# Two attention layers in one unrolled stream, with 64-row scores and no mask matmuls

### What is the reference?

```python
# block 1: H = 16 heads of dh = 8
q = query @ wq + query @ Aq @ Bq * LORA_SCALE
k = query @ wk
v = query @ wv + query @ Av @ Bv * LORA_SCALE
q, k = apply_rope(q), apply_rope(k)                # per head
scores = einsum('bhqd,bhkd->bhqk', q, k) / sqrt(dh)
scores = where(causal, -1e9, scores)
out = softmax(scores) @ v                          # heads joined
x = layernorm(x + out @ wo)
# block 2: ln1, full attention (no mask) over the same 16 heads, then experts
h = layernorm(x) * ln1_w + ln1_b
q, k, v = split(h @ w_qkv)
x = x + (softmax(q @ k.T / sqrt(8)) @ v) @ w_proj
h = layernorm(x) * ln2_w + ln2_b
e = argmax(h @ gate_w + gate_b)                    # one expert of 8 per token
x = layernorm(x_in + (x + gelu(h @ w1[e]) @ w2[e]))  # x_in: output of block 1
```

### What was edited?

Both attentions become one stream of 224 steps (96 causal, 128 full), all unrolled, by layer, batch and group. The closing of the causal attention and the projection of the second one are put between steps, one batch at a time: batch 0 while batch 1 is still in the causal attention, batch 1 while batch 0 is in the full one. The maxima run 13 steps ahead over both layers. A stack has 64 rows, and two heads stand in the two halves of the array; the ninth product of parts and the maxima are in a second pair of tiles (`qe`, `ke`), added by a second matmul. The mask of the maxima is added by VectorE as it reduces, and the mask of the probabilities is set to zero by GpSimd after the exponential. The diff, cut to its core:

```diff
-NIT = B * GROUPS
-MROW = 96
-AHEAD = 6
+PAIRS = 2
+HALF = P // 2
+NG = LAYERS * B * GROUPS
+AHEAD = 5
+STEPS = [(n, *step) for n in range(NG) for step in steps_of(group_of(n)[0] == 0)]
+UNITS = [(n, *unit) for n in range(NG) for unit in units_of(group_of(n)[0] == 0)]
+UPS = 2
+LEAD = KB + AHEAD
+PREPARE = [FIRST[GROUPS * (b + 1)] + 3 for b in range(B)]
+TURN_ATTN, PRODUCT, OUTER, INNER = (quarter_steps(n) for n in (0, 2, 3, 4))
+TURN_HAT, PROJECT_Q, PROJECT_K, PROJECT_V = (quarter_steps(n) for n in (6, 8, 9, 11))
+REST_Q, REST_K, PART3_Q, PART3_K = (quarter_steps(n) for n in (9, 10, 10, 11))
+STORE = {PREPARE[b] + 16: b for b in range(B)}
+LOAD = {FIRST[n - 2] + 1: n for n in range(SLOTS, NG)}
...
+    # GpSimd
+        def mask(s):
+            for pair in range(PAIRS):
+                block_of_pair = probs[:, (2 * s + pair) % PROBS, :, 0:P]
+                pool.wait_ge(exp_done, 2 * s + pair + 1)
+                nc.gpsimd.affine_select(out=block_of_pair, in_=block_of_pair, compare_op=ALU.is_ge, fill=0.0, base=0,
+                                        pattern=[[0, 2], [1, P]], channel_multiplier=-1).then_inc(masked, 1)
+        for s in range(-LEAD, END):
+            if s in TURN_MAXIMA:
+                split(*TURN_MAXIMA[s])
+            if 0 <= s < NS and diagonal[s]:
+                mask(s)
...
+    # TensorE
+        def unit(u):
...
+            claim(("unit", u, 0), ("unit", u, 1))
+            for half in range(2):
+                rows = slice(HALF * half, HALF * half + HALF)
+                to = bank_of(("unit", u, half))
+                nc.tensor.matmul(ring[to][:, 0:w],
+                                 qm[rows, n % SLOTS, qb // QPC, pair, qb % QPC * P:qb % QPC * P + P],
+                                 km[rows, n % SLOTS, pair, ck * CH:ck * CH + w],
+                                 start=True, stop=True).then_inc(bank_made[to], 1)
+        def scores(s, pair):
...
+                pe.wait_ge(exp_done, 2 * (s - 1) + pair + 1)
+            for q_stack, k_stack, first in ((qm, km, True), (qe, ke, False)):
+                for half in range(2):
+                    rows = slice(HALF * half, HALF * half + HALF)
+                    mm = nc.tensor.matmul(st[pair][:, half, 0:w], k_stack[rows, slot, pair, kb * P:kb * P + P],
+                                          q_stack[rows, slot, qc, pair, q0:CH], start=first, stop=not first)
+            mm.then_inc(st_ready, 1)
+        def values(s):
...
+            pe.wait_ge(exp_done, 2 * s + 2)
+            if diagonal[s]:
+                pe.wait_ge(masked, masked_before(s + 1))
...
+            if unit_at(s, 0) is not None:
+                unit(unit_at(s, 0))
+            if 0 <= s < NS:
...
+                scores(s, 0)
+                scores(s, 1)
+            if unit_at(s, 1) is not None:
+                unit(unit_at(s, 1))
+            if 1 <= s <= NS:
+                values(s - 1)
+            if s in TURN_MAXIMA:
+                turn_maxima(*TURN_MAXIMA[s])
...
+    # VectorE, for each half of a unit
+                dve.wait_ge(*made(key))
+                if diag:
+                    nc.vector.tensor_tensor_reduce(masked_scores[:, bank_of(key), 0:w], m["mask"][:, CH - w:CH], bank[:, 0:w],
+                                                   1.0, -3e38, ALU.add, ALU.max, to
+                                                   ).then_inc(bank_read[bank_of(key)], 1)
+                else:
+                    nc.vector.tensor_reduce(to, bank[:, 0:w], X, ALU.max).then_inc(bank_read[bank_of(key)], 1)
```

More of the change, by code:

```diff
@@ L12 @@
-import struct
 from contextlib import ExitStack
@@ L42 @@
 KB = T // P
+VD = DH + 1
 VW = 32
 SLOTS = 3
-AHEAD = 6
+AHEAD = 5
 RING = 3
@@ L57, with steps_of @@
 MASKED = -1e30
-TWO_ONES = struct.unpack("<f", bytes([0x80, 0x3F, 0x80, 0x3F]))[0]
-def attention_steps(causal):
+def steps_of(causal):
     steps = []
@@ L69, in attention_steps, with units_of @@
     return steps
-def max_units(causal):
+def units_of(causal):
     units = []
     for qc in range(NCH):
-        for j in range(HG):
+        for pair in range(PAIRS):
             for qb in range(QPC * qc, QPC * qc + QPC):
@@ L80, in max_units, with group_of @@
                     if w > 0:
-                        units.append((j, qb, ck, w))
+                        units.append((pair, qb, ck, w, causal and (qb + 1) * P == ck * CH + w))
     return units
+def group_of(n):
+    return n // (B * GROUPS), n // GROUPS % B, n % GROUPS
+STEPS = [(n, *step) for n in range(NG) for step in steps_of(group_of(n)[0] == 0)]
+UNITS = [(n, *unit) for n in range(NG) for unit in units_of(group_of(n)[0] == 0)]
+NS = len(STEPS)
+UPS = 2
+assert len(UNITS) == UPS * NS
@@ new lines, with unit_at @@
+FIRST = [min(i for i, step in enumerate(STEPS) if step[0] == n) for n in range(NG)] + [NS]
+CHUNK_END = {(n, c): max(i for i, step in enumerate(STEPS) if step[:2] == (n, c)) for n in range(NG) for c in range(NCH)}
+LEAD = KB + AHEAD
+def unit_at(s, k):
+    u = UPS * (s + LEAD) + k
+    return u if u < len(UNITS) else None
+LAST_UNIT = {(n, c): max(i for i, unit in enumerate(UNITS) if unit[0] == n and unit[2] // QPC == c)
+             for n in range(NG) for c in range(NCH)}
+JOIN_AT = {(u // UPS - LEAD, u % UPS): key for key, u in LAST_UNIT.items()}
@@ new lines, with quarter_steps @@
+TURN_MAXIMA = {u // UPS - LEAD + 1: key for key, u in LAST_UNIT.items()}
+COPY_OUTPUTS = {e + 1: key for key, e in CHUNK_END.items()}
+TURN_OUTPUTS = {e + 2: key for key, e in CHUNK_END.items()}
+assert len(TURN_MAXIMA) == len(LAST_UNIT) and len(TURN_OUTPUTS) == len(CHUNK_END)
+PREPARE = [FIRST[GROUPS * (b + 1)] + 3 for b in range(B)]
+def quarter_steps(offset):
+    return {PREPARE[b] + 4 * g + offset: (b, g) for b in range(B) for g in range(NCH)}
+TURN_ATTN, PRODUCT, OUTER, INNER = (quarter_steps(n) for n in (0, 2, 3, 4))
@@ new lines, with ring_order @@
+TURN_HAT, PROJECT_Q, PROJECT_K, PROJECT_V = (quarter_steps(n) for n in (6, 8, 9, 11))
+REST_Q, REST_K, PART3_Q, PART3_K = (quarter_steps(n) for n in (9, 10, 10, 11))
+STORE = {PREPARE[b] + 16: b for b in range(B)}
+LOAD = {FIRST[n - 2] + 1: n for n in range(SLOTS, NG)}
+END = NS + 2
+def ring_order():
+    order = []
+    for s in range(-LEAD, END):
+        for k in range(UPS):
+            u = unit_at(s, k)
+            if u is not None:
+                order += [("unit", u, 0), ("unit", u, 1)]
+        for what, at in (("maxima", TURN_MAXIMA), ("outputs", TURN_OUTPUTS), ("attn", TURN_ATTN),
+                         ("product", PRODUCT), ("hat", TURN_HAT), ("q", PROJECT_Q), ("k", PROJECT_K),
+                         ("v", PROJECT_V)):
+            if s in at:
+                order.append((what, *at[s]))
+    return order
@@ L85, in build @@
+PLACE = {key: n for n, key in enumerate(ring_order())}
 def build(nc, t, out):
@@ L121, in build @@
         m["closing_in"] = sem("closing_in")
-        m["q_filled"], m["k_filled"] = sem("q_filled"), sem("k_filled")
         m["slots_cleared"] = sem("slots_cleared")
-        def probabilities(inner, name):
-            return inner.enter_context(nc.sbuf_tensor(f"{name}_probs", [P, PROBS, 2, CH], F32))
         with ExitStack() as inner, nc.Block() as block:
[L129 to L152, removed]
+            attend(nc, inner, block, m, t, sem)
         with ExitStack() as inner, nc.Block() as block:
@@ L220, in _ @@
         sp.wait_ge(rope_loaded, 32)
+        sp.dma_start(w_qkv[:], t["L0_ffn_w_qkv"]).then_inc(w2_loaded, 16)
         for n, w_out, norm in (("a1", "L0_attn_wo", "L0_ffn_ln1"), ("a2", "L0_ffn_w_proj", "L0_ffn_ln2")):
             wo, lw, lb = m["closing"][n]
-            sp.dma_start(wo[:], t[w_out]).then_inc(m["closing_in"], 16)
+            rows = t[w_out].rearrange("(half g r) d -> g half r d", half=2, g=GROUPS)
+            for g in range(GROUPS):
+                sp.dma_start(wo[GW * g:GW * g + GW, :], rows[g]).then_inc(m["closing_in"], 16)
             sp.dma_start(lw[:], t[norm + "_w"].rearrange("(p o) -> p o", o=1)).then_inc(m["closing_in"], 16)
@@ L357, in project @@
+    bank, rot_bank = ([m["st"][:, CH * i:CH * i + CH] for i in k] for k in ((0, 2), (1, 3)))
+    straight, crossed, qk = sb("straight", [P, CH]), sb("crossed", [P, CH]), sb("qk", [P, 2, CH])
     parts = m["probs"][:].rearrange("p s j q -> p (s j q)").bitcast(BF16)[:, 0:2 * PARTS * B * T].rearrange(
@@ new lines, in project, with _ @@
+    plan = [("item", 0)]
+    for n in range(1, len(items)):
+        plan += [("item", n), ("rest", n - 1)]
+    plan.append(("rest", len(items) - 1))
+    @block.tensor
+    def _(pe):
+        for n, (b, which, c) in enumerate(items):
+            tokens = m["xT"][:, columns(n)[1]]
+            if n == 0:
+                pe.wait_ge(w["ready"], 4)
+            pe.wait_ge(w["x_copied"], max(NCH * b + c + 1, min(2 * n + 2, 4)))
+            if n >= 2:
+                pe.wait_ge(whole, n - 1)
+            nc.tensor.matmul(bank[n % 2], w["qk"[which]], tokens, start=True, stop=True)
```

(244 more changed lines are left out.)

764 lines of the change are left out of this document (300 added, 464 removed).

### What does the profiler show before the change?

One profiled execution on the slowest core, in us unless ns is written; L12 is line 12 of the kernel. 1 busy time (PEld: TensorE's weight loads), 2 busy tenths in 40 slices (PEclk: granted clock), 3 DMA queues, 4 the chain that ended last, 5 costly groups with the idle time before them and its releaser, 6 DMA issues. The chain is left out here.

```text
span 913.1 us, 16033 instructions
## 1 busy us (share of the span) xinstructions
PE 793.6 (87%) x4958; PEld 331.9 (36%) x4959; DVE 650.4 (71%) x1364; ACT 471.4 (52%) x588; POOL 190.7 (21%) x338
## 2 busy tenths in 40 slices
PE   4739999989999986489999999899999999970795
PEld 2313444434444434212333333233333332260684
DVE  3949887867888607489888888788888985051364
ACT  1400655645655672401666666576666667820442
POOL 7211121021021104400101010101010101046387
PEclk9955999999999997855999999999999999975898
DMA  4250210220210000530201010010201000462231
GB/s 107 76 154 14 55 41 16 53 55 4 54 53 2 1 2 9 138 104 2 48 7 43 13 40 16 14 42 3 53 1 53 2 1 2 133 184 81 76 89 29
DMA packets 29455, 42.65 MB, mean 47 GB/s; under 512 B 6775, under 2 KB 22280, under 8 KB 28224
## 3 DMA queue, kind: packets, MB, share of 16 engines
q1 hardware_dynamic: 27168, 37.21, 15.1%
q0 software_dynamic: 1600, 3.36, 1.1%
q10 hardware_dynamic: 608, 1.07, 0.5%
HBM read 28.74 MB, written 12.93 MB: 46 GB/s over the span
## 5 line engine op out<-in xcount | busy, mean ns | idle before, releaser
L889 DVE TENSOR_REDUCE a_maxima<-mx 128x1 f32<-128x512 f32 (+3 forms) x896 | 514.2, 627 | 107.2 <-PE mx L745 56.1
L872 ACT ACTIVATE a_probs<-st 128x1024 f32<-128x1024 f32 x448 | 394.4, 931 | 294.0 <-PE st L755 184.8
L742 PE MATMUL mx<-ks,qs 96*128 96x512 bf16 (+3 forms) x896 | 322.6, 388 | 37.3 <-issue 24.0
L755 PE MATMUL st<-qs,ks 128*128 128x512 bf16 (+3 forms) x896 | 254.2, 360 | 1.7 <-ACT a_probs L872 1.5
L772 PE MATMUL po<-a_probs,vst 128*32 128x512 f32 (+3 forms) x1792 | 219.4, 562 | 0.6 <-ACT a_probs L872 0.6
L742 PEld LDWEIGHTS mx<-ks,qs 96*128 96x128 bf16 x896 | 81.9, 99 | 291.4 <-DVE a_maxima L889 207.7
L701 POOL TENSOR_TENSOR a_mparts<-a_mrows,a_zeros 16x128 bf16<-16x128 f32 x32 | 14.3, 445 | 569.9 <-DVEq L905 569.9
L755 PEld LDWEIGHTS st<-qs,ks 128*128 128x128 bf16 x896 | 84.7, 98 | 85.5 <-ACT a_probs L872 21.5
L772 PEld LDWEIGHTS po<-a_probs,vst 128*32 128x32 f32 x1792 | 35.3, 108 | 82.8 <-issue 72.1
L745 PE MATMUL mx<-mask_qk,identb 128*128 128x128 bf16 x256 | 58.3, 237 | 0.0
L758 PE MATMUL st<-mask_kq,identb 128*128 128x128 bf16 x256 | 50.6, 220 | 0.0
(11 more groups left out here) (159 smaller groups left out, 539.5 us busy)
## 6 DMA issues: line engine op xcount, KB each, us to landing
qs<-parts_q SPq DMA_DIRECT2D x48, 192.0 KB
ks<-parts_k SPq DMA_DIRECT2D x48, 192.0 KB
w<-in_L_ffn_w SPq DMA_DIRECT2D x8, 512.0 KB, 7.6
parts_q<-a_probs SPq DMA_DIRECT2D x12, 256.0 KB, 4.4
parts_k<-a_probs SPq DMA_DIRECT2D x12, 256.0 KB, 4.5
slots<-no_token SPq DMA_DIRECT2D x1, 2955.5 KB, 12.6
moe_taken<-slots SPq DMA_DIRECT2D x23, 128.5 KB, 2.1
qs<-a_mparts SPq DMA_DIRECT2D x96, 4.0 KB, 1.7
```

Of the source, the lines that this page charges most:

```text
L742: mm = nc.tensor.matmul(ring[bank][:, 0:w], qs[0:MROW, slot, qb // QPC, j, qb % QPC * P:qb % QPC * P + P], ks[0:MROW, slot, j, ck * CH:ck ...
L755: mm = nc.tensor.matmul(st[pair][:, jj, 0:w], ks[:, slot, j, kb * P:kb * P + P], qs[:, slot, qc, j, q0:CH], start=True, stop=not diagonal)
L872: nc.scalar.activation(probs[:, (2 * h + pair) % PROBS, :, 0:w], st[pair][:, :, 0:w], ACT.Exp).then_inc(exp_done, 1)
L889: nc.vector.tensor_reduce(maxima[:, slot, qb // QPC, QPC * j + qb % QPC, ck:ck + 1], ring[bank][:, 0:w], X, ALU.max).then_inc(ring_read, 1)
```

### How long did it take before?

| | |
|---|---|
| median of 3 runs | 915.58 us (913.33 to 915.62) |
| the profiled execution | 914.9 us, span 913.1 us |
| PE busy | 793.6 us (87%), 4958 matmuls |
| DVE busy | 650.4 us (71%) |
| ACT busy | 471.4 us (52%) |
| POOL busy | 190.7 us (21%) |

### What was predicted before the run?

The prediction took VectorE's reduces of the score maxima as the largest remaining load: 70 (head) + 622 (VectorE's work at 92% busy) + 28 (last steps) + 113 (tail) = 833 us, put at 825 us, range 780 to 872 us.

### What happened to the run time?

Change in run time: -4.8%.

The changed kernel takes 871.45 us (median of 4 runs, 866.34 to 873.44) against 914.46 us of the kernel before beside it: ratio 0.9522, 95% interval 0.9477 to 0.9566. It is faster by 43 us, and about 90 us were forecast, to 825 us with a range of 780 to 872 us.

A forecast was written before the change was run, and what follows sets the result against it.

The forecast's parts named there:

- TensorE's work is not the limit in the full attention, its order is: Second attention's step: VectorE reduces 2.48 us, then idles 0.35 us behind a matmul; TensorE waits 0.84 us for a bank.
- The two halves of the array run at once: Scores for the maxima: two 64-row matmuls run together, halving their time; if not, about 960 us (slower: chance 0.09).
- VectorE's work in both attentions is 557 us, and 15 us more for the masked reduces: VectorE between 70 and 800 us: 557 us of work must remain; masked reduces add an estimated 15 us.
- VectorE is 92% busy over the whole stream: Guessed share between a step's 88% and a full engine, turning VectorE's work into 622 us.
- The last 13 steps add 28 us: End of the stream, no reduces left: about 2.1 us a step, bounded by exponentials and values, 28 us together.
- The head of 70 us and the tail of 113 us stay: Kernel's start and end: 70 us and 113 us, kept unchanged in the sum.
- From 833 to 825 us: Sum lowered to the likeliest case: some idle time counted twice; the profile's span runs about 2 us under measured time.
- The mask matmuls: Causal attention: TensorE's mask matmuls, spanning 50.6 + 50.1 us, are removed by the change.

### Why was the prediction wrong, and what the runs showed?

The main cause of the outcome: the change is faster by 43 us because it closed the gap between the two attentions, and by only 43 us, where about 90 us were forecast, because VectorE was kept waiting in the causal attention. From the last copy of outputs of the causal attention to the first of the full one it was 113 us before and 28 us after. With the closings, the projection and the lead-in put back into a gap and all else of the change kept, the kernel took 928.91 us, 57.5 us more than the changed kernel and 1.5% more than the one before. The causal attention went from 238 to 288 us. With only GpSimd's order changed, so that it masks before it splits the maxima, the kernel took 839.66 us and the causal attention 256 us: 31.8 us of the missing gain were a queue.

The forecast added up a head of 70 us, VectorE's work at an assumed busy share, 28 us for the last steps and a tail of 113 us. Its steps, one by one:

- **TensorE's work is not the limit in the full attention, its order is.** Not shown. Before, VectorE was busy 2.48 of 2.83 us in a step (88%) and waited 0.35 us for a matmul. After, from 458 us to the last reduce at 726.3 us, it was busy 256.8 of 268.3 us, 96%, more than the 92% assumed. But the 0.84 us that the prediction read as a wait of TensorE is idle time of the weight loads. The matmuls, whose ends the profile models, leave no gap at that place: those of the values ran from 641.26 to 642.32 us and the next scores began at 642.26 us. TensorE was busy 314.19 of 320 us there, and the change also shortened its work, as two halves take the time of one matmul. No run separates its work from its order.
- **The two halves of the array run at once.** Right: pairs of 64-row matmuls with 512 columns start 0.21 to 0.22 us apart.
- **VectorE's work in both attentions is 557 us, and 15 us more for the masked reduces.** The 557 us were right, the 15 us did not come: VectorE was busy 557.4 us from 70 us to its last reduce, and 651.7 us in the whole kernel against 650.4 us before. Its masked reduces start as close behind one another as plain ones, about 0.61 us at 512 elements.
- **VectorE is 92% busy over the whole stream.** This is the step that failed. From 70 to 726.3 us VectorE was busy 557.4 of 656.3 us, 85%, where the forecast had 622 us. At 92% the same work takes 606 us, so the share cost 50 us, and the 15 us that did not come hid 16 us of them. A busy share that was seen in the full attention was spread over the causal one, where VectorE had been busy only 73% (217.57 of 300 us). It was 75% there after the change (224.02 of 300 us). From 88 to 458 us, the causal attention and the first steps of the full one, VectorE worked 285.5 of 370 us, 77%; at 92% that is 310 us, so 60 us were missed there, of which the 96% behind 458 us gave back 11 us. The main reason in the causal part lies in an order that the diff shows: GpSimd takes the five operations of a split (five times 0.42 to 0.45 us) before the masks of a step, and TensorE, in order, holds at the values until the masks are done, nine times and 19.0 us in four groups, up to 2.2 us at once. The prediction says that the masking moves to GpSimd, ahead of the values, and has no wait for it in its sum.
- **A second loss, which the prediction had no term for:** TensorE waited for both banks of a pair before it started the first half. With each bank waited for by itself the kernel took 843.28 us, 28.2 us less; with both edits 814.1 us, and VectorE's share in the causal attention was 87%. So 825 us was within reach of this design, with another order of waits and masks than the one it has.
- **The last 13 steps add 28 us.** Right: from the end of the last reduce (726.3 us) to the last copy of outputs (755.1 us) it was 29 us.
- **The head of 70 us and the tail of 113 us stay.** Right: the first copy of outputs comes at 103 us, and at 102 us before; the span ends 116 us behind the last copy, and 115 us before.
- **From 833 to 825 us.** The sum was 833 us; taking 8 us off for idle time counted twice made the miss larger, and the 2 us by which the measured time exceeds the span would have had to be added.
- **The mask matmuls.** Their removal was worth something: with the 256 of the probabilities put back on TensorE, and none on GpSimd, the kernel took 854.0 us against 840.38 us with no mask, 13.6 us. It did not show in the changed kernel's time, as GpSimd's queue took 31.8 us in their place.

The longer causal attention is not all loss. It holds 51 us more of VectorE's work than before (219.2 against 168.4 us), which the weaving moved there, and it also took 256 us, as with the masks first, when the closing, the projection and the lead-in were taken out of it and the queue was left as it was. What stays open is the split of the 57.5 us of the weaving: the kernel with it undone had 132 us between the attentions, 19 us more than the kernel before, and which order of that work causes this was not tried. Batch 1's closing and projection also make the full attention 336 instead of 320 us; whether another place among the steps is cheaper was not tried either.

### What carries over to other kernels?

A share of busy time holds for the stage in which it was read; price each stage with its own, and ask what keeps the engine idle there, before one share is put on a whole stream. When work moves to an idle engine, read that engine's program order: here the masks cost nothing in their own time (50.5 us of GpSimd) and 31.8 us by standing behind a split that nobody needed yet, so what an in-order engine waits for soonest goes first in its partner's queue. Where two pieces of work are issued together from a small ring, claim each buffer just before its own piece, and put the closing of one layer and the lead-in of the next among the steps of the stream: that gave 28.2 us and some 57 us.

### What did the runs show of the hardware?

- A wait costs more than its length, through the clock. In four causal groups the mean granted clock was 0.94 with 19.0 us of waits for the masks and 1.00 without them, and TensorE's busy time for nearly the same work 111.90 and 104.61 us. The groups took 19.3 us less, while TensorE's waits for masks and banks together fell only by 15.1 us, from 30.5 to 15.4 us. The clock fell to 1.2 GHz five times in these groups, each time within 1.5 us of the end of a wait of 2.1 to 2.2 us for the masks, though not behind each of these waits. The Trainium skill ("TensorE: Matmul & The Clock Gate", HAM oscillation) tells of a matmul kernel whose waits for DMA, some 3 to 5 us each, send the array back to the slower clock; the trace agrees that waits do, and here shorter ones came before it.
- Adding a mask as VectorE takes the maximum costs nearly nothing here: at 512 columns masked reduces start 0.61 us apart, as plain ones do, and with 256 of them the engine's busy time was 651.7 us against 650.4 us, though each shows a second instruction of 0.08 us that reads the accumulator.
- Reduces that follow without a gap overlap: one takes 0.68 us and four in a row take 2.48 us. VectorE's busy time fell from 651.7 to 640.1 us with the same instructions, when only TensorE's waits for the banks were moved.
